# Expert numbers of a routed feed-forward layer: packed into words, loaded once, and taken apart by shift and mask

### What is the reference?

```python
def _L0_ffn_ref(x, gate_w, w1, w2):            # E = 8, TOP_K = 2, D = 256, hidden 1024
    gate_logits = jnp.einsum('bsd,ed->bse', x, gate_w)
    top_v, top_i = jax.lax.top_k(gate_logits, TOP_K)
    gates = jax.nn.softmax(top_v, axis=-1)
    combine = jnp.sum(jax.nn.one_hot(top_i, NUM_EXPERTS) * gates[..., None], axis=-2)
    out = jnp.zeros_like(x)
    for e in range(NUM_EXPERTS):
        h = jax.nn.relu(jnp.einsum('bsd,fd->bsf', x, w1[e]))
        y = jnp.einsum('bsf,df->bsd', h, w2[e])
        out = out + combine[..., e, None] * y
    return out

x = x + xattn(layernorm(x), ctx, ctx, mask, ...)
x = x + _L0_ffn_ref(layernorm(x), gate_w, w1, w2)
```

### What does the change do?

Seven expert numbers (three bits each) are packed into one 32-bit word: word w holds those of tiles 6w to 6w+6. VectorE makes the seven words with a clear, seven multiplications and a sum, where it converted 39 numbers before. TensorE loads the seven words into seven registers before the first tile. In each step the two expert numbers are made from a register by shift and mask, with the shift worked out from the loop's register. The loop over tiles on TensorE becomes a series, one for each word: steps 0 and 1 are written out, then come a loop of two passes (tiles 2 to 5), five loops of three passes (six tiles each), and tiles 36 to 38 written out. The loops of the other engines stay as they were.

```diff
+SPAN = 6
+WORDS = (ST + SPAN - 1) // SPAN
...
-        exp_f = carve(ST)
-        exp_i = carve(ST).bitcast(I32)
+        exp_f = carve(WORDS * SPAN + 1)
+        exp_part = picked[:, 0:WORDS, 0:SPAN + 1]
+        exp_word = gate_c[:, 0:WORDS]
+        exp_i = carve(WORDS).bitcast(I32)
...
-            def expert(j):
-
-                return pe.value_load(exp_i[0:1, col(j)], min_val=0, max_val=E - 1)
+            words = [pe.value_load(exp_i[0:1, w:w + 1], min_val=0, max_val=E ** (SPAN + 1) - 1) for w in range(WORDS)]
+
+            def expert(j, w):
+
+                return (words[w] >> ((j - w * SPAN) * 3)) & (E - 1)
...
-            def step4(j, par):
+            def step4(j, par, w):
 
                 if live(j + 2, ST):
                     rows_T(j + 2, par)
-                w2_of = pairs_of(E + expert(j))
+                w2_of = pairs_of(E + expert(j, w))
                 if live(j + 1, ST):
-                    w1_of = split(expert(j + 1))
+                    w1_of = split(expert(j + 1, w))
                     wait(pe, gT_done, j + 2)
...
-            w1_of = split(expert(0))
+            w1_of = split(expert(0, 0))
...
-            pass4(pe, step4)
+
+            for w in range(WORDS):
+                first, end = w * SPAN, min((w + 1) * SPAN, ST)
+                if w == 0:
+                    step4(0, 0, 0)
+                    step4(1, 1, 0)
+                    first = 2
+                if end + 1 >= ST:
+                    for j in range(first, end):
+                        step4(j, j % 2, w)
+                else:
+                    with pe.Fori(first // 2, end // 2) as i:
+                        for u in range(2):
+                            step4(i * 2 + u, u, w)
...
-            chain(nc.vector.tensor_reduce(exp_f[:, :], exp_cmp[:, :, :], AX.X, ALU.add))
-            chain(ts(exp_f[:, :], exp_f[:, :], float(E - 1), None, ALU.min))
-            nc.vector.tensor_copy(exp_i[:, :], exp_f[:, :]).then_inc(exp_done, 1)
+            chain(nc.vector.memset(exp_f[:, ST:], 0.0))
+            chain(nc.vector.tensor_reduce(exp_f[:, 0:ST], exp_cmp[:, :, :], AX.X, ALU.add))
+            chain(ts(exp_f[:, 0:ST], exp_f[:, 0:ST], float(E - 1), None, ALU.min))
+
+            for i in range(SPAN + 1):
+                last = nc.vector.tensor_scalar(exp_part[:, :, i], exp_f[:, i:i + (WORDS - 1) * SPAN + 1:SPAN], float(E ** i), None, ALU.mult)
+            chain(last)
+            chain(nc.vector.tensor_reduce(exp_word[:, :], exp_part[:, :, :], AX.X, ALU.add))
+            nc.vector.tensor_copy(exp_i[:, :], exp_word[:, :]).then_inc(exp_done, 1)
```

More of the change, by code:

```diff
@@ L1291, in _ @@
                                                  ALU.mult, ALU.mult))
-            chain(tt(exp_cmp[:, :, :], exp_f[:, :].unsqueeze(2).to_broadcast([P, ST, E]),
+            chain(tt(exp_cmp[:, :, :], exp_f[:, 0:ST].unsqueeze(2).to_broadcast([P, ST, E]),
                      const("iota_e").unsqueeze(1).to_broadcast([P, ST, E]), ALU.is_equal))
```

### What did one profiled run look like?

One profiled execution on the slowest core, in us unless ns is written; L12 is line 12 of the kernel. 1 busy time (PEld: TensorE's weight loads), 2 busy tenths in 40 slices (PEclk: granted clock), 3 DMA queues, 4 the chain that ended last, 5 costly groups with the idle time before them and its releaser, 6 DMA issues. The chain is left out here.

```text
span 573.0 us, 11805 instructions
## 1 busy us (share of the span) xinstructions
PE 410.8 (72%) x2724; PEld 270.8 (47%) x2725; DVE 355.4 (62%) x1052; ACT 279.0 (49%) x655; POOL 232.9 (41%) x281
## 2 busy tenths in 40 slices
PE   6768387677597777413877787788777787788880
PEld 2334255454264444212655565556555565565650
DVE  2789777888265898795555545545555455555550
ACT  1566355667656676540444444434444444444440
POOL 0544556564243444063243344444444444334331
PEclk9898557989896985655999989989999999999995
DMA  7888700112721115000022222222122112222111
GB/s 209 257 253 274 322 2 1 37 37 47 272 95 57 55 55 211 20 0 27 19 39 37 37 37 37 37 37 35 29 37 36 31 34 37 37 37 37 29 20 18
DMA packets 22584, 41.88 MB, mean 73 GB/s; under 512 B 3393, under 2 KB 17090, under 8 KB 21410
## 3 DMA queue, kind: packets, MB, share of 16 engines
q1 hardware_dynamic: 12770, 23.01, 12.1%
q0 software_dynamic: 7488, 10.23, 11.0%
q10 hardware_dynamic: 2304, 8.39, 4.7%
HBM read 29.95 MB, written 9.57 MB: 69 GB/s over the span
## 5 line engine op out<-in xcount | busy, mean ns | idle before, releaser
L649 PE MATMUL bank<-w_sb,x_sb 128*128 x312 | 121.7, 391 | 47.5 <-DVE x_sb L1317 47.0
L1313 DVE TENSOR_TENSOR work<-bank,work 128x256 f32<-128x256 f32 x156 | 66.3, 425 | 126.1 <-ACT work L849 126.1
L639 PE MATMUL bank<-x_sb,w_sb 128*128 128x256 f16 x624 | 141.1, 281 | 0.4 <-issue 0.4
L849 ACT COPY work<-bank 128x256 f32<-128x256 f32 x156 | 58.1, 372 | 170.5 <-PE bank L640 164.9
L640 PE MATMUL bank<-x_sb,w_sb 128*128 128x128 f16 x624 | 124.1, 225 | 0.0
L961 POOL DMA_INDIRECT out<-x_sb,row_sb x39 | 62.1, 1592 | 124.7 <-DVE x_sb L1327 120.9
L650 PE MATMUL bank<-w_sb,x_sb 128*128 x312 | 86.8, 278 | 0.0
L639 PEld LDWEIGHTS bank<-x_sb,w_sb 128*128 x624 | 62.7, 101 | 43.0 <-issue 3.4
L1317 DVE SCALAR_TENSOR_TENSOR x_sb<-work,x_sb 128x256 f16<-128x256 f32 x156 | 65.4, 419 | 5.8 <-ACT x_sb L854 2.0
L854 ACT ACTIVATE x_sb<-work 128x256 f16<-128x256 f32 x156 | 65.3, 419 | 6.8 <-DVE work L1313 6.8
L640 PEld LDWEIGHTS bank<-x_sb,w_sb 128*128 x624 | 62.6, 100 | 4.4
(11 more groups left out here) (168 smaller groups left out, 751.9 us busy)
## 6 DMA issues: line engine op xcount, KB each, us to landing
w_sb<-in_w ACTq DMA_DIRECT2D x16, 512.0 KB, 4.3
w_sb<-in_w SPq DMA_DIRECT2D x8, 1024.0 KB, 7.2
x_sb<-in_ctxT SPq DMA_DIRECT2D x16, 128.0 KB, 3.5
w_sb<-in_xq SPq DMA_DIRECT2D x4, 512.0 KB, 5.1
x_sb<-in_xr SPq DMA_DIRECT2D x1, 2048.0 KB, 8.4
w_sb<-w_sb SPq DMA_DIRECT2D x16, 128.0 KB, 2.4
out<-wkv_sb SPq DMA_DIRECT2D x16, 128.0 KB, 1.7
x_rows<-vgb_sb SPq DMA_DIRECT2D x16, 128.0 KB, 1.8
```

Of the source, the lines that this page charges most:

```text
L639: nc.tensor.matmul(dst, w_hi, g, start=(c == 0), stop=False)
L649: nc.tensor.matmul(y_ps[par][:, :], h_hi, w[:, f * 2 * D:(f + 1) * 2 * D], start=(f == 0), stop=False)
L849: nc.scalar.copy(h_sb[:, q * 2 * P:(q + 1) * 2 * P].rearrange("p (f t) -> p f t", f=2), lead_of(q)).then_inc(hlead_done, 1)
L1313: nc.vector.tensor_tensor(h, rest_of(q), h, ALU.add).then_inc(hsum_done, 1)
```

### What were the times without the change?

| what | value |
|---|---|
| median of 3 executions | 574.48 us (573.73 to 575.8) |
| profiled execution | 574.77 us, its span 573.0 us |
| TensorE products (PE) | 410.8 us busy, 72% |
| TensorE weight loads (PEld, overlap PE) | 270.8 us busy, 47% |
| VectorE (DVE) | 355.4 us busy, 62% |
| ScalarE (ACT) | 279.0 us busy, 49% |
| GpSimd (POOL) | 232.9 us busy, 41% |
| mean granted TensorE clock | 0.871 of full speed |

### What did the forecast say?

The prediction took TensorE to bound the expert tiles, its two loads per step causing the gap. 54 us removed less 19 us remaining gives 35 won; with 4 us of charges, 574.5 - 35 + 4 = 543.5, predicted 544 us, range 531 to 559.

### Did it help?

The kernel now needs 6.1% less time.

| | before | after |
|---|---|---|
| median | 574.15 us (573.73 to 575.8, 4 executions) | 539.3 us (538.03 to 540.42, 4 executions) |
| ratio, 95% interval | | 0.9387 (0.9359 to 0.9416) |
| profiled execution, its span | 574.77 us, 573.0 us | 540.42 us, 538.6 us |

A forecast was written before the change was run, and what follows sets the result against it.

The forecast's parts named there:

- A read's price, 0.7 us: TensorE's expert tiles: each load of an expert number with its address was read as costing some 0.7 us.
- What was put back, 0.5 us a step or 19 us: TensorE's steps: shifts, masks and shift arithmetic replacing the loads were guessed to leave a 0.5 us gap, 19 us in all.
- the 54 us of the prediction: Ahead of layer 2: standing still removed with the loads, 38 x 1.4 + 0.5, about 54 us.
- The rival that shift and mask are worked out anew for many products: TensorE's tiles: shift and mask remade for many of a tile's products, time about 590 us; slower had chance 0.06.
- The charges, 2 us for the loops and 2 us ahead of the tiles: 2 us for entering six loops instead of one; 2 us for VectorE's added operations and seven loads ahead of the tiles.
- VectorE's split of the hidden values: Ahead of layer 2: the profile's named cause of 36.4 us of waits, rejected because that split finished most of a tile earlier.
- The room of the other engines: Expert tiles: VectorE, ScalarE and GpSimd have room, since they wait for TensorE in each tile.
- TensorE sets the pace in the tiles: Expert tiles: TensorE's products follow without a gap except once per tile, 1.4 us ahead of layer 2's first product.

### Why was the prediction right?

**The main cause of the outcome.** In nearly every expert tile (26 times in the 31 steps from 330 to 560 us) the kernel before stood still on TensorE for 1.4 us, because it read two expert numbers from SBUF into registers between the transposition and the first product of layer 2. The change replaced these reads by register arithmetic. The wait fell to 0.30 us in every second step and to none in the others, the step from one tile to the next from 7.446 to 6.486 us, and the kernel from 574.15 to 539.3 us (ratio 0.9387, interval 0.9359 to 0.9416). Four runs tie the time to the reads. With one read per step instead of two, the step was 6.868 us and the time 555.09 us. With the number taken from the loop's register, no read at all, the step was 6.171 us and the time 525.59 us. With one read moved into the middle of a step, a gap of 0.64 us opened there. With the six loops alone and the reads kept, the time was 578.06 us against 575.2 us.

**A read's price, 0.7 us.** I took it from the written-out steps before (1.26 us with two reads, 0.54 us with one). Measured: 0.58 us for the first of two taken out, net of a mask and a shift; 0.64 us where one stood alone; (7.446 - 6.171)/2 = 0.64 us for each when both were out, net of the masks. The estimate was slightly high, and holds where no products have been handed on ahead (below).

**What was put back, 0.5 us a step or 19 us.** The prediction guessed that a gap of 0.5 us remains in each step. After the change 0.30 us stand before layer 2 in every second step, and 0.3 us more in the first chunk of products in each step, where the next tile's number is made (0.95 us against 0.66 us before). The step of the change is 6.486 - 6.171 = 0.315 us longer than that of the kernel without reads, with the number taken from the loop's register by a mask; six loops in place of one account for 7.490 - 7.446 = 0.044 us of it. Of the 1.275 us that the reads cost, 0.96 us were won. Over 38 steps the reads cost 38 x 1.275 = 48 us and not the 54 us of the prediction, and 38 x 0.315 = 12 us were put back, the loops' part of a step included, and not its 19 for the gap and 2 for the loops. Both terms were too large and partly cancel: that the sum came within 5 us of the measured time is in part luck. Over the whole stretch of the tiles the gain is 37.2 us, beside my 54 - 19 - 2 = 33 us. The rival that shift and mask are worked out anew for many products did not come about: in the order of TensorE's instructions they are made three times in two steps.

**The charges, 2 us for the loops and 2 us ahead of the tiles.** The loops alone cost 3.7 us (2.3 to 5.1). Ahead of the tiles it was about 0.9 us: 0.4 us by which VectorE's packing outran its idle 0.50 us, and 0.5 us on the first transposition. The seven reads take place while TensorE waits for the first gather, 5.99 us in the profile after against 5.12 us before. The two errors cancel: 4.6 us beside 4 us.

**Whom the profile named.** Before, 36.4 us of TensorE's waits stood beside VectorE's split of the hidden values. The prediction set that aside because the split of that chunk was done most of a tile earlier. That reading was too generous. The split that layer 2 at 402.39 us needed is this one:

```profile
398.91 0.45 DVE L1317 SCALAR_TENSOR_TENSOR x_sb<-work,x_sb 128x256 f16<-128x256 f32 x1
```

It ended at 399.36 us, 3.0 us ahead, in a step of 7.1 us; that is still clear of the 1.4 us of standing still. The split is the same work after the change, and its name is gone from the list. With one read per step instead of two, the gaps of alternate steps bore VectorE's name or none, at 0.83 us (12.5/15) and 0.76 us (10.7/14).

**The room of the other engines.** VectorE, ScalarE and GpSimd were said to have room. They had it for much more: with one register for all tiles TensorE was busy for 50.00 of 50.00 us, and they kept up with a step of 5.464 us:

```profile
350.00:400.00 50.00, 50.00 (x478) 38.84 (x477) 35.43 (x92) 28.59 (x83) 27.93 (x38) 1.00 0.29 47
```

The columns of this line for 350 to 400 us are the stretch, then busy us and instructions of TensorE's products, its weight loads, VectorE, ScalarE and GpSimd, then the granted clock, the share of DMA and GB/s. VectorE is busy for 35.43 us of 50. TensorE's clock is no part of the gain: before, it was 1.00, its 2.4 GHz level, from 400 to 450 us, and the steps in that stretch still took 7.3 to 7.6 us.

**What the prediction didn't see: why a read shows at all.** I treated it as a fixed price of 0.7 us, in tiles where TensorE's products set the pace. With no address instructions between the products, two unused reads put into each step cost only 0.11 us (5.570 against 5.464 us), and the profile lists no wait. So a read holds up the handing on of TensorE's instructions. TensorE itself stands still only where no products have been handed on ahead. In the kernel before and in the changed one, an address instruction stands ahead of 40 of a step's 48 products. A chunk of six products (two of layer 2, four of layer 1) then takes 0.68 us; with the addresses made once it takes 0.655 us. The runs fit with a reserve that does not form at that pace.

The kernel before bears this out by itself. In four of its steps between 330 and 520 us, after a first step's 1.5 us of standing still, the granted clock fell to 0.50, the 1.2 GHz level, for about 3 us. One of them, with the line of its slow stretch first (us, busy us and instructions of TensorE's products, its weight loads, VectorE, ScalarE and GpSimd, then granted clock, share of DMA, GB/s):

```profile
381.00:384.00 3.00, 3.00 (x17) 2.02 (x16) 0.42 (x1) 0.37 (x1) 1.82 (x3) 0.50 0.19 12
380.30 0.39 PE L649 MATMUL bank<-w_sb,x_sb 128*128 x1 [1.51 <-DVE x_sb L1317]
381.32 0.63 PE L649 MATMUL bank<-w_sb,x_sb 128*128 x1
382.60 0.63 PE L649 MATMUL bank<-w_sb,x_sb 128*128 x1
...
385.91 0.38 PE L649 MATMUL bank<-w_sb,x_sb 128*128 x1
386.56 0.38 PE L649 MATMUL bank<-w_sb,x_sb 128*128 x1
...
387.22 0.39 PE L480 MATMUL bank<-ident,x_sb 128*128 128x128 f16 x4
387.52 0.39 PE L649 MATMUL bank<-w_sb,x_sb 128*128 x1
```

A chunk took 382.60 - 381.32 = 1.28 us, far longer than the 0.68 us at which its instructions come elsewhere, so a reserve could form. Afterwards a chunk took 0.65 us (385.91 to 386.56), and the next step's two reads opened no gap: 0.30 us from the transposition to layer 2, where the second step of a pass at 402.39 us took 1.73 us. The whole step took 387.52 - 380.30 = 7.22 us, against 7.11 us for its like at full clock: the time lost to the slow clock came back at the reads. The prediction said that TensorE sets the pace in the tiles; in this kernel the handing on of its instructions did, and not its products.

The read in the middle of a step opened its gap although its value was used a step later, which speaks against the use of the value as the cause. The Trainium skill, TensorE: Matmul & The Clock Gate, section Architectural detail, gives TensorE a queue of 64 instructions. The trace agrees in that products are held ahead of the engine: where they had been handed on ahead, two reads left no gap (0.30 us at 387.22 us above). How many it holds is in no row.

**What stays open.** The fill of the queue is in no row, so the missing reserve is inferred from these paces and gaps. The register instructions that follow each read were not priced apart from it. Nor were the masks told apart from the address instructions in the 0.71 us a step between the kernel that takes the number from the loop's register and the one that uses one register for all tiles.

### What carries over to other kernels?

Where one engine sets the pace and stands still once per pass, look at what its own order holds there, register reads among it, before believing the wait named beside the gap. A stretch in which the engine runs slower shows whether its products or the handing on of its instructions set the pace: half the clock for about 3 us made a step of 7.11 us only 0.11 us longer here. Steps with fewer of the suspects (two reads 1.26 us, one read 0.54 us) give the price of one ahead of any change. Reading several small numbers once and taking them apart by shift and mask won 0.96 of the 1.275 us a step that the reads had cost. A run that freezes the number shows the floor: 502.56 us here, so what is left to win lies in the making of addresses, 40 of them a step, and in the shifts.

### What did the runs show of the hardware?

- A read of a register from SBUF cost TensorE's order about 0.64 us a time (two per step: 1.275 us; one alone in the middle of a step: 0.64 us) where address instructions stood between the products, and 0.11 us for two where none did. In the kernel before it cost nothing visible in the steps that followed a stretch at half clock (0.30 us from the transposition to layer 2, against 1.73 us).
- Addresses made from a register in each step cost up to 0.71 us of a 6.171 us step, masks included. A chunk of six products with five address instructions took 0.68 us, and 0.655 us without them, about 0.2 us a step; the rest is at the step's start and around the transposition (0.3 us ahead of it in every second step).
- The difference between the two steps of a loop's pass can vanish. In the kernel before, the steps alternate between 7.3 and 7.6 us; with one register for all tiles every step takes 5.46 or 5.47 us.
